# One-hot packs with the chunk as innermost index, and the last layer's weights in three bf16 parts

## The edit

One-hot packs of all three layers are stored with the chunk as innermost index: comparisons now have runs of six adjacent bf16 values in every operand (a table each_value repeats each number six times), and TensorE reads a chunk's matrix with a step of six. Layer 0's split into three parts moves from GpSimd to TensorE, which recomputes the rows and subtracts the parts above in PSUM, and ScalarE, which rounds each part. The last layer splits its weights into three bf16 parts once, multiplies one bf16 one-hot by all three in one instruction, and adds three bf16 products a chunk in PSUM. The loads of two weight matrices move behind the middle layer, as their memory holds a pack until then.

```diff
--- before.py
+++ after.py
@@ -130,7 +131,8 @@
 
         ident = sb("ident", [P, P])
         ones = sb("ones", [P, P])
-        iota_bf = sb("iota_bf", [P, P], BF16)
+        each_value = sb("each_value", [P, P, PACK], BF16)
+        neg_ident = sb("neg_ident", [P, P], BF16)
         node_no = sb("node_no", [P, T])
         node_last = sb("node_last", [P, 1])
         first_cols = sb("first_cols", [P, P])
...
@@ -241,36 +242,40 @@
         code_turned = other_load.bitcast(BF16)[:, 0:CHUNKS0]
         oh_memory = sort_memory[:, 2 * SF:5 * SF].bitcast(BF16)
         PL, PC = PACK * P, PACK * CT
-        pack_extra = sb("pack_extra", [P, PL + PC], BF16)
 
         def pack(memory):
 
-            return (memory[:, 0:PL].rearrange("p (c f) -> p c f", c=PACK),
-                    memory[:, PL:PL + PC].rearrange("p (c f) -> p c f", c=PACK))
+            return (memory[:, 0:PL].rearrange("p (f c) -> p f c", c=PACK),
+                    memory[:, PL:PL + PC].rearrange("p (f c) -> p f c", c=PACK))
 
         packs0 = [pack(oh_memory[:, u * (PL + PC):(u + 1) * (PL + PC)]) for u in range(OH)]
 
         packs1 = [pack(m.bitcast(BF16)) for m in (flat(coef[0]), flat(coef[1]), flat(wt_all), flat(looked_up))]
-        packs1 += [pack(pack_extra[:, :])]
+        packs1 += [pack(w_ffn[:, :].bitcast(BF16))]
         turned0 = (low_turned, code_turned)
         turned1 = [flat(R3)[:, a:a + CHUNKS0 // 2].bitcast(BF16) for a in (NP // 2 + 512, NP // 2 + 512 + CHUNKS0 // 2)]
 
         HALF = CHUNKS0 // 2
         turned_again = [[sort_memory[0:CE, (2 * i + k) * HALF:(2 * i + k + 1) * HALF].bitcast(BF16) for k in range(2)]
                         for i in range(2)]
-        W0_AT, STAGE1_AT, W1_AT, STAGE0_AT = 4 * HALF, 6 * HALF, 6 * HALF + MW, 6 * SF - MW
-        weights_turned = [sort_memory[:, a:a + CHUNKS0] for a in (W0_AT, W1_AT)]
+        PARTS_AT = [4 * HALF, 7 * HALF]
+        STAGE0_AT, STAGE1_AT = 6 * SF - MW, PARTS_AT[1]
+        weight_parts = [sort_memory[:, a:a + 3 * HALF].bitcast(BF16).rearrange("p (k n) -> p k n", k=3) for a in PARTS_AT]
+        weights_turned = [shared[:, a:a + CHUNKS0] for a in (8192, 8192 + CHUNKS0)]
         weights_stage = [sort_memory[:, a:a + MW] for a in (STAGE0_AT, STAGE1_AT)]
-        assert W1_AT + CHUNKS0 <= 6 * SF and STAGE0_AT >= STAGE1_AT + MW and STAGE0_AT >= 5 * SF
+        assert 8192 + 2 * CHUNKS0 <= RC * T and STAGE0_AT >= STAGE1_AT + MW and STAGE0_AT >= 5 * SF
+        assert PARTS_AT[1] + 3 * HALF <= 6 * SF
 
         WLOW, WCODE = PACK * P, PACK * CT
+        WMEMORY = (WLOW + 4 * WCODE) // 2
 
         def weighted_pack(m, a):
-            return (m[:, a:a + WLOW].rearrange("p (c f) -> p c f", c=PACK),
-                    m[:, a + WLOW:a + WLOW + WCODE].rearrange("p (c f) -> p c f", c=PACK),
-                    m[:, a + WLOW + WCODE:a + WLOW + WCODE + WCODE // 2].bitcast(BF16).rearrange("p (c f) -> p c f", c=PACK))
-
-        wpacks = [weighted_pack(flat(m), a) for m in (R1, R3) for a in (0, WLOW + WCODE + WCODE // 2)]
+            bits = m[:, a:a + WMEMORY].bitcast(BF16)
+            return (bits[:, 0:WLOW].rearrange("p (f c) -> p f c", c=PACK),
+                    bits[:, WLOW:WLOW + 3 * WCODE].rearrange("p (k f c) -> p k f c", k=3, c=PACK),
+                    bits[:, WLOW + 3 * WCODE:WLOW + 4 * WCODE].rearrange("p (o f c) -> p o f c", o=1, c=PACK))
+
+        wpacks = [weighted_pack(flat(m), a) for m in (R1, R3) for a in (0, WMEMORY)]
         weighted_cols = [shared[:, i * T * WRC:(i + 1) * T * WRC].rearrange("p (t r) -> p t r", t=T) for i in range(2)]
         assert 2 * T * WRC <= RC * T and len(wpacks) == WRING
 
...
@@ -282,7 +287,8 @@
         ajobs = [("wt", k) for k in ("1r", "1i", "2r", "2i", "l1")]
         ajobs += [("xT0", g) for g in range(G)]
         ajobs += [(k, g) for g in range(G) for k in ("h1r", "h1i")]
-        ajobs += [("pair", j) for j in range(-(-T // 2))]
+        pair_parts = [(k - part, part) for k in range(PAIR_JOBS + 2) for part in range(3) if 0 <= k - part < PAIR_JOBS]
+        ajobs += [("pair", j, part) for j, part in pair_parts]
         ajobs += [(k, j) for k in ("low", "code") for j in range(-(-MT // 4))]
         ajobs += [(k, g) for g in range(G) for k in ("h2r", "h2i")]
         ajobs += [(k, j) for k in ("low1", "code1") for j in range(-(-MT // 4))]
...
@@ -488,7 +491,9 @@
                         .then_inc(row_scan_stored, 16)
 
             store_row_scan(0)
-
+            sp.wait_ge(built_taken, 2 * RG * RS)
+            sp.dma_start(w_ffn1, ffn1_w).then_inc(loaded["ffn"], 16)
+            sp.dma_start(w_ffn2, ffn2_w.rearrange("(c p) f -> p c f", p=P)).then_inc(loaded["ffn"], 16)
             sp.wait_ge(starts_stored, 32)
             for g in range(G):
                 a = 4 * g
...
@@ -562,26 +567,8 @@
             pool.affine_select(out=ident[:, :], in_=ident[:, :], compare_op=ALU.not_equal, fill=1.0, base=0,
                                pattern=[[-1, P]], channel_multiplier=1).then_inc(const_step, 1)
             pool.wait_ge(const_step, 10)
-            pool.tensor_copy(iota_bf[:, :], iota_f[:, :]).then_inc(consts_ready, 1)
-
-
-            done = [0]
-
-            def split(ins):
-
-                done[0] += 1
-                ins.then_inc(split_step, 1)
-                pool.wait_ge(split_step, done[0])
-
-            for j in range(-(-T // 2)):
-                a, b = 2 * j, min(2 * j + 2, T)
-                whole = stage_pair[:, a:b, :]
-                high, mid, low = (part[:, a:b, :] for part in split_pair)
-                pool.wait_ge(a_taken, AJ["pair", j] + 1)
-                split(pool.tensor_copy(high, whole))
-                split(pool.tensor_tensor(whole, whole, high, ALU.subtract))
-                split(pool.tensor_copy(mid, whole))
-                pool.tensor_tensor(low, whole, mid, ALU.subtract).then_inc(split_done, 1)
+            pool.tensor_copy(each_value[:, :, :], iota_f[:, :].rearrange("p (f o) -> p f o", o=1).to_broadcast((P, P, PACK)))\
+                .then_inc(consts_ready, 1)
 
 
             pool.wait_ge(firsts_stored, 16)
...
@@ -708,13 +695,18 @@
 
             pe.wait_ge(coef_ready, 1)
             pe.wait_ge(a_taken, AJ["h1i", G - 1] + 1)
-            for j in range(-(-T // 2)):
-                b = a_bank(("pair", j))
+            pe.wait_ge(neg_ready, 1)
+            for j, part in pair_parts:
+                b = a_bank(("pair", j, part))
+                if part:
+                    pe.wait_ge(a_taken, AJ["pair", j, part - 1] + 1)
                 for t in range(2 * j, min(2 * j + 2, T)):
                     o = b[:, (t % 2) * 256:(t % 2) * 256 + 256]
                     pe.matmul(o, cols_of(T2, t), coef[0][:, 0:2, :].rearrange("p a f -> p (a f)"), start=True, stop=False)
                     mm = pe.matmul(o, cols_of(T3, t), coef[0][:, 2:4, :].rearrange("p a f -> p (a f)"),
-                                   start=False, stop=True)
+                                   start=False, stop=part == 0)
+                    for above in range(part):
+                        mm = pe.matmul(o, neg_ident[:, :], split_pair[above][:, t, :], start=False, stop=above == part - 1)
                 mm.then_inc(a_ready, 1)
 
 
...
@@ -742,8 +734,8 @@
                 if not first or held >= 0:
                     pe.wait_ge(built_taken, g * RS + (held + 1))
                 for c in range(PACK):
-                    mm = pe.matmul(bank[4 + i % CBANKS][:, c * CT:(c + 1) * CT], packs[i % OH][0][0:CE, c, :],
-                                   packs[i % OH][1][0:CE, c, :], start=True, stop=True)
+                    mm = pe.matmul(bank[4 + i % CBANKS][:, c * CT:(c + 1) * CT], packs[i % OH][0][0:CE, :, c],
+                                   packs[i % OH][1][0:CE, :, c], start=True, stop=True)
                 mm.then_inc(built, 1)
 
             def own_rows(layer, g, hr, hi, free):
...
@@ -776,7 +768,7 @@
             bank_pair = [0]
 
 
-            pe.wait_ge(split_done, -(-T // 2))
+            pe.wait_ge(a_taken, AJ["pair", PAIR_JOBS - 1, 2] + 1)
             for i in range(RS):
                 build(packs0, 0, i, first=True)
 
...
@@ -1014,8 +1007,9 @@
                 if n >= CBANKS:
                     pe.wait_ge(wtaken, n - CBANKS + 1)
                 for c in range(PACK):
-                    mm = pe.matmul(bank[4 + n % CBANKS][:, c * CT:(c + 1) * CT], low[0:CE, c, :], code[0:CE, c, :],
-                                   start=True, stop=True)
+                    for k in range(3):
+                        mm = pe.matmul(bank[4 + n % CBANKS][:, c * CT:(c + 1) * CT], low[0:CE, :, c], code[0:CE, k, :, c],
+                                       start=k == 0, stop=k == 2)
                 mm.then_inc(wbuilt, 1)
 
             def weighted_sums(q, ts):
...
@@ -1087,15 +1081,17 @@
                 take(("wt", k), wt[k][:, :], width=P)
             act.wait_ge(a_taken, AJ["wt", "2i"] + 1)
             act.activation(wt2i_neg[:, :], wt["2i"][:, :], ACT.Copy, scale=-1.0).then_inc(negated, 1)
```

(49 more changed lines are left out.)

## The program it belongs to

```python
edge_index = jnp.stack([src, dst])
x = _layernorm(x + _L0_gnn_ref(...))   # complex weights: out = w0*h + sum_k w[1+k]*h[nbrs[:, k]], twice
x = _layernorm(x + _L1_gnn_ref(...))   # GCN: segment_sum(norm * (x@W.T+b)[row], col), relu, norm, + x
x = _layernorm(x + _L2_gnn_ref(...))   # segment_max of h[src]-h[dst], two products, norm, gelu FFN, norm
x = _layernorm(x + _L3_gnn_ref(...))   # below

def _L3_gnn_ref(x, edge_index, edge_weight, W):
    out = x @ W
    ei = jnp.concatenate([edge_index, jnp.stack([loop, loop])], axis=1)
    ew = jnp.concatenate([edge_weight, jnp.ones((n,), dtype=x.dtype)], axis=0)
    row, col = (ei[0], ei[1])
    degree = jax.ops.segment_sum(ew, row, num_segments=n) + 1.0
    deg_inv_sqrt = degree ** (-0.5)
    norm = deg_inv_sqrt[row] * ew * deg_inv_sqrt[col]
    messages = out[col] * norm[:, None]
    return jax.ops.segment_sum(messages, row, num_segments=n)
```

## The kernel as it stood

| | |
|---|---|
| time, median of 3 | 3417.42 us (3415.71 to 3417.44) |
| profiled execution | 3419.35 us, span 3417.5 us |
| granted TensorE clock, mean | 0.742 |
| VectorE busy | 2778.4 us (81%) x4173 |
| TensorE busy | 2131.6 us (62%) x13469 |
| GpSimd busy | 1266.2 us (37%) x1094 |
| ScalarE busy | 638.3 us (19%) x1150 |

### Its profile

The page is one execution under the profiler, slowest core; times in us unless marked ns, Lnnn a source line. Parts: engine busy times, 40 slices in busy tenths (PEclk is TensorE's granted clock), DMA queues, the critical chain, the costliest instruction groups (busy, mean ns, idle before and its releaser), DMA issues.

```text
span 3417.5 us, 39425 instructions
## 1 busy us (share of the span) xinstructions
PE 2131.6 (62%) x13469; PEld 1645.9 (48%) x13469; DVE 2778.4 (81%) x4173; ACT 638.3 (19%) x1150; POOL 1266.2 (37%) x1094
## 2 busy tenths in 40 slices
PE   4000699999957626333333333333585999999996
PEld 3000355555523314323222322222355999999996
DVE  8999999324999954888887888897438899989998
ACT  2000333200034401111111111111121222223221
POOL 4200300230009923777777777777540000003000
PEclk8555699997989965555555555555685999989998
DMA  1000121141400002555555555555400000001000
GB/s 47 0 0 13 60 102 68 44 167 46 170 7 14 0 19 72 150 155 148 150 151 152 149 147 150 148 147 153 98 25 0 1 1 1 1 1 40 1 1 20
DMA packets 158386, 240.99 MB, mean 71 GB/s; under 512 B 68579, under 2 KB 85621, under 8 KB 155822
## 3 DMA queue, kind: packets, MB, share of 16 engines
q10 hardware_dynamic: 59328, 108.03, 9.9%
q0 software_dynamic: 32832, 60.12, 7.6%
q1 hardware_dynamic: 66093, 71.03, 6.2%
HBM read 154.90 MB, written 84.17 MB: 70 GB/s over the span
## 4 chain that ended last, share of the span: by engine, by line
PE 38%; POOL 25%; DVE 21%; issue 12%; DMA 3%; ACT 0%; DVEq 0%; POOLq 0%; SPq 0%; ACTq 0%
POOL shared L607 19%; PE bank L1017 13%; PE bank L1024 8%; PE bank L769 6%; POOL T L634 6%; DVE sort_memory L1396 3%; DVE sort_memory L1397 3%; PE bank L772 3%; DMA shared<-table,idx 2%; PE bank L690 1%; PE bank L692 1%; PE bank L745 1%; DMA idx<-m_dram 1%; DVE sort_memory L1383 1%; DVE sort_memory L1371 1%
## 5 line engine op out<-in xcount | busy, mean ns | idle before, releaser
L607 POOL DMA_INDIRECT shared<-table,idx x816 | 823.5, 1009 | 350.2 <-issue 242.0
L852 PE MATMUL bank<-ident,shared 128*128 128x128 f32 x816 | 227.5, 434 | 679.4 <-DMA shared<-table,idx 679.4
L634 POOL DMA_INDIRECT T<-row_scan,last_row x50 | 221.6, 4433 | 876.4 <-DMA row_scan<-T 861.8
L1017 PEld LDWEIGHTS bank<-R 99*128 99x128 f32 x4200 | 543.0, 201 | 6.0 <-issue 3.3
L1017 PE MATMUL bank<-R 99*128 99x75 f32 x4200 | 533.3, 281 | 5.2 <-DVE R L1794 3.1
L852 PEld LDWEIGHTS bank<-ident,shared 128*128 128x128 f32 x816 | 146.1, 217 | 760.6 <-DMA shared<-table,idx 756.3
L1575 DVE TENSOR_TENSOR_SCAN shared<-shared,bank 128x512 f32<-128x512 f32 x204 | 261.1, 1280 | 185.5 <-PE bank L852 125.9
L1024 PE MATMUL bank<-shared,R 128*128 128x216 f32 (+1 forms) x1500 | 338.6, 356 | 0.0
L1791 DVE TENSOR_TENSOR R<-sort_memory,iota_bf 99x768 f32<-99x768 bf16 x350 | 334.1, 954 | 0.0
L1180 ACT ACTIVATE shared<-bank 128x512 f32<-128x512 f32 x204 | 121.8, 597 | 962.5 <-PE bank L860 953.5
L1256 ACT ACTIVATE shared<-bank 128x450 f32<-128x450 f32 x350 | 197.2, 563 | 550.3 <-PE bank L1017 550.3
(11 more groups left out here) (344 smaller groups left out, 2837.7 us busy)
## 6 DMA issues: line engine op xcount, KB each, us to landing
shared<-restart_max ACTq DMA_DIRECT2D x208, 256.0 KB, 3.7
scan<-shared ACTq DMA_DIRECT2D x204, 256.0 KB, 3.4
shared<-count_dram SPq DMA_DIRECT2D x10, 2812.5 KB, 9.9
count_dram<-shared SPq DMA_DIRECT2D x7, 2812.5 KB, 8.2
shared<-table,idx POOLq DMA_INDIRECT x816, 3.3
idx<-m_dram SPq DMA_DIRECT2D x204, 2.0 KB
T<-keep_rows SPq DMA_DIRECT2D x2, 1575.0 KB, 6.7
row_scan<-T SPq DMA_DIRECT2D x12, 256.0 KB, 3.1
```

What stands on the lines that cost most here:

```text
L607: pool.indirect_dma_start(rows[:, s, j, :], None, table_dram, bass.IndirectOffsetOnAxis(ap=idx[s][:, j:j + 1], axis=0))\
L634: pool.indirect_dma_start(whole_rows[:, t, :], None, row_scan, bass.IndirectOffsetOnAxis(ap=last_row[:, t:t + 1], axis=0))\
L852: mm = pe.transpose(bank[s][:, j:512:4], rows[:, s, j, :], ident[:, :])
L1017: mm = pe.matmul(bank[4 + n % CBANKS][:, c * CT:(c + 1) * CT], low[0:CE, c, :], code[0:CE, c, :], start=True, stop=True)
```

## Forecast, written ahead of the run

VectorE was taken to set the pace in the middle layer, TensorE in the last. Terms of -90, -20, -24 and -150 us, against about 7 us of splitting and gathers 25 us late, made about -250: 3165 us, range 3090 to 3280.

## Timing with the edit

New time over old: 1.0586, so slower.

The changed kernel takes 3621.10 us (median of 4 runs, 3611.89 to 3635.07) against 3417.43 us: 1.0586 times as long, 95% interval 1.0532 to 1.0639. The profiled execution took 3615.32 us.

What follows compares the result with a forecast made beforehand.

Steps and rivals of the forecast that it cites:

- VectorE at two elements at a time: One-hot comparisons with all 16-bit operands packed: VectorE was assumed to handle two elements at a time, for part of the cost at least.
- TensorE's builds in the last layer: Last layer: builds add 0.7 to 1.2 us a pack on TensorE, taken as 1.75 us a pack in all, -150 us.
- The sums: Last layer: TensorE was to keep 0.67 us of sums a pack beside the builds.
- First layer: TensorE is nearly as loaded as VectorE there, so only the opening packs gain: -20 us.
- Middle layer: Some 150 packs fall from 1.41 towards TensorE's 0.96 us and gathers slip into VectorE's new gaps: -90 us.
- The sort: It loses the GpSimd splits beside it, which slowed 62 operations to 1.11 us against 0.72 us later: -24 us.
- Splitting the weights: A cost against the gain, about 7 us.
- The last layer's gathers: Held by a VectorE without gaps, they were to come some 25 us late, a cost against the gain.
- The other side: Runs of six get no faster rate; last layer 2.9 us a pack, about 3640 us; chance of slower 0.08.

## Looking back

### Why the prediction was wrong

The main cause of the loss is the read of TensorE's moving operand. A build is the small matmul that multiplies a chunk's two one-hot matrices, 128 stationary columns by 75 moving ones. With the chunk as innermost index a chunk's 75 columns lie six elements apart, and a build of the last layer, back to back with its weight load, takes 106 ns. With both operands read in consecutive elements (the same instructions on other numbers) the build takes 34 ns and the kernel 3068.95 us in place of 3621.10. With the moving operand alone read so, it takes 46 ns and 3098.86 us; with the stationary operand alone, 102 ns and 3602.19 us (one run each).

- **VectorE at two elements at a time, right.** The forecast assumed that runs of six packed 16-bit elements would go faster, at least in part. The 768-element comparison fell from 0.96 to 0.55 us, the 450-element one from 0.63 to 0.39, and the 1350-element multiplication took 0.855 us: (0.855 - 0.393) us over 900 elements is 0.51 ns an element, half of the old 1.04 (0.96 - 0.63 over 318). This agrees with the Trainium skill, VectorE: DVE Perf Modes, section Rules for kernel authors, which gives a packed bf16 tensor_tensor 2x. A pack costs VectorE 1.54 us where it is the limit (the kernel with both operands read in consecutive elements), against the forecast's 1.6.
- **TensorE's builds in the last layer, the step that failed.** The forecast kept 0.67 us of sums a pack and added 0.7 to 1.2 us for eighteen builds. With consecutive reads that would have been enough: eighteen took 0.62 us when the changed kernel was run so. With the step of six they took 1.90 us. The step on TensorE's reads stands in the diff but had no term in the sum. So the last layer, forecast at 1.75 us a pack and -150 us, took 2.88 us (1008 over 350) and +232 us. With both operands read in consecutive elements it took 559 us, 217 less than before.
- **The sums, a smaller miss.** The 0.67 us came from taking the builds' busy time, 1.52 us, off the old pack. From start to start the old builds took 1.29 us, and the sums take 0.19 us a record at the full clock, some 0.8 us a pack (1500 records over 350 packs).
- **The clock, a term that was missing.** In the last layer the granted clock was 0.85; with the moving operand packed and the same instructions it was 0.97. The builds with the step take as long at either of its levels, 1.92 us with the clock at 0.50 (1.2 GHz) and 1.90 us with it at 1.00 (2.4 GHz). The fp32 sums around them do pay for the lower one: six records take 2.24 us there (3119.60 to 3121.84, 0.37 each), and at the high one four take 0.75 (3123.74 to 3124.49, 0.19 each). Builds of 1.90 us and sums of 0.8 us make 2.7 us a pack, and the stage took 2.88. So the low clock cost some 0.2 us a pack, about 60 us of the stage; this is an estimate from those numbers. The windows of the eighteen builds at either level (the third number from the end is the granted clock):

```profile
3117.68:3119.60 1.92, 1.92 (x20) 1.92 (x18) 0.33 (x1) 0.00 (x0) 0.00 (x0) 0.50 0.00 0
3124.49:3126.39 1.90, 1.90 (x20) 1.89 (x18) 1.10 (x2) 0.03 (x1) 0.00 (x0) 1.00 0.00 0
```

- **First layer: forecast -20 us, measured +46.** There TensorE sets the pace, busy in all 312 us from 351 to 663, and its slow builds lengthen a pack from 1.36 us (500.08 to 501.44 in the kernel before) to 1.78 (481.19 to 482.97). With both operands read in consecutive elements that stage took 313 us against 329, close to the forecast.
- **Middle layer: forecast -90 us, measured -59.** The mechanism held. VectorE waits for TensorE, and the 25 gathers, 24 us of GpSimd's time, now run between its operations and are done before them; before, one gather was held for 167 us and the rest followed behind. But a pack fell from 1.41 to 1.21 us (builds starting at 1101.13 and 1102.34), not towards 0.96, for the same slow reads. With both operands read in consecutive elements the stage gained 124 us.
- **The sort: forecast -24 us, measured -31.** With GpSimd's splits gone the stretch from 40 to 110 us holds 107 VectorE operations in place of 62. A 512-element operation of the sort that took up to 1.53 us beside the splits takes 0.69 there, as it did in the kernel before from 120 us on.
- **Splitting the weights: forecast 7 us, measured 8** (2564.53 to 2572.65).
- **The last layer's gathers, forecast 25 us late, were not.** VectorE waited 413 us for builds in that layer, and the gathers took those gaps. With both operands read in consecutive elements VectorE had next to no gaps (2.6 us of waits), the first gather was held for 203.83 us, and VectorE waited 32.8 us for the gathers at the end, as the forecast had it.
- **The other side.** The rival that the forecast named, runs of six with no faster rate and about 3640 us, came near the measured time by another cause. Its pack of 2.9 us was also below the 3.1 us that the forecast's own terms give at the old rate. The chance of 0.08 for slower was too small because no rival looked at TensorE's side of the new layout.

With the last layer alone put back to fp32 and six builds a pack the kernel took 3392.19 us, 0.9902 of the time before. So the other parts, slow reads included, are worth 25 to 35 us, and the last layer, where a pack has three times as many slow builds, turns them into a loss.

### What to carry to other kernels

A layout that makes one engine's innermost run long makes another engine's read step: price the change at the producer and at every consumer, TensorE's moving operand first. Splitting a product into three bf16 parts pays such a price three times. Where a faster producer makes another engine the limit, take that engine's time from a row with the new access pattern, or treat it as unknown and widen the range.

### What the runs showed of the hardware

A bf16 moving operand of 75 columns with a step of six elements (12 bytes), its stationary operand packed, took 102 ns, about 1.36 ns a column, three times the 34 ns that the whole packed matmul took. The same step on the 128-column stationary operand cost 4 to 12 ns a matmul. Why the two reads differ, and what other steps or widths cost, was not tried. The Trainium skill, SBUF — State Buffer, section Door 1: The DMA port swizzle, in the note on SBUF "cachelines", speaks of 16-byte lines that need at least two hits each for full rate, and of 8 bf16 elements as the distance that is free. The step of six lands 1.33 times in a 16-byte line, so the slow read agrees with its first sentence; the moving operand does not agree with the second, and the measurement decides.

The builds with the step took the same time at either level of the clock (1.92 us at 0.50, 1.90 at 1.00). Packed, they did not: the changed kernel with both operands read in consecutive elements took 1.15 us for eighteen at 0.50 (2472.01 to 2473.16) and 0.62 us at 1.00.

```profile
2472.01 1.35 PE L1011 MATMUL bank<-R 99*128 99x75 bf16 x18
2473.16 1.79 PE L1018 MATMUL bank<-shared,R 128*128 128x216 f32 x4
```

The window around them:

```profile
2472.00:2475.00 3.00, 3.00 (x27) 2.71 (x26) 3.00 (x7) 0.56 (x1) 0.00 (x0) 0.50 0.00 0
```

A gather on GpSimd was held for 203.83 us while VectorE ran 395 operations with two inputs that followed each other without a gap, and ended 0.8 us after the last of them; 25 gathers ran in 24 us where VectorE waited a fraction of a microsecond a pack. The Trainium skill, SBUF — State Buffer, section SBUF: two separate sides, describes the port pair that the two engines share as an exclusive lock held for a whole instruction. The held gather agrees with such a lock in kind; that it did not get in between 395 instructions is what this trace shows, and what the gather needed was not tried.

TensorE was busy in 1007 of the last layer's 1008 us and its granted clock still fell to 0.85. The moving operand read packed, with the same instructions, brought it back to 0.97. The slow builds alone do not lower it: in the first layer of the changed kernel, where six of them alternate with six bf16 sums of 450 columns, it stayed at 1.00. Why it fell in the last layer was not tried beyond that. The window of the first layer:

```profile
351.00:663.00 312.00, 312.00 (x1996) 209.62 (x1995) 130.20 (x301) 89.08 (x162) 23.59 (x25) 1.00 0.15 60
```
